# Transposing the softmax's probabilities on VectorE in 32x32 blocks

## The diff under test

The normalised probabilities go into a dense 128x512 tile `pn` in one VectorE operation in place of two. Then eight VectorE transposes, each over 32 partitions and 8 blocks of 32 columns, write the 32x32 blocks of both diagonal 64x64 blocks to their transposed places in `pT`, which now has two buffers, zeroed once. TensorE's 8 transposes into `ps_t` and ScalarE's copy of them to SBUF are gone with their semaphores. The product with the values stays in its step and waits for VectorE's eight transposes; the next exponent waits for one normalisation in place of two.

```diff
--- before.py
+++ after.py
@@ -41,10 +41,6 @@
     return 2 * c + 5
 
 
-def t_slot(c):
-    return 2 * c + 6
-
-
 def o_slot(c):
     return 2 * c + 7
 
@@ -124,8 +120,8 @@
         aoT = sb("aoT", KCH * 512)
         ef = sb("ef", 512, F32)
         eb = sb("eb", 512)
-        pm = sb("pm", 2 * 1024)
-        pT = sb("pT", 1024)
+        pn = sb("pn", 512)
+        pT = sb("pT", 2 * 1024)
         th = sb("th", 2 * 512, F32)
         x1b = sb("x1b", 2 * E)
         boutb = sb("boutb", E, F32)
@@ -160,13 +156,13 @@
         d_load = [sem("d_load%d" % i) for i in range(RING)]
         d_keep = [sem("d_keep%d" % i) for i in range(RING)]
 
-        p_v, p_q, p_k, p_s, p_t, p_o = (sem("p_" + n) for n in ("v", "q", "k", "s", "t", "o"))
+        p_v, p_q, p_k, p_s, p_o = (sem("p_" + n) for n in ("v", "q", "k", "s", "o"))
         p_w, p_xt, p_g, p_u, p_d = (sem("p_" + n) for n in ("w", "xt", "g", "u", "d"))
 
-        a_v, a_q, a_k, a_e, a_t, a_o = (sem("a_" + n) for n in ("v", "q", "k", "e", "t", "o"))
+        a_v, a_q, a_k, a_e, a_o = (sem("a_" + n) for n in ("v", "q", "k", "e", "o"))
         a_th, a_xt = sem("a_th"), sem("a_xt")
 
-        v_init, v_max, v_sub, v_sum, v_rc, v_p = (sem("v_" + n) for n in ("init", "max", "sub", "sum", "rc", "p"))
+        v_init, v_max, v_sub, v_sum, v_rc, v_p, v_t = (sem("v_" + n) for n in ("init", "max", "sub", "sum", "rc", "p", "t"))
         v_st, v_h, v_r1, v_bn1, v_mv1 = (sem("v_" + n) for n in ("st", "h", "r1", "bn1", "mv1"))
         v_nb, v_nf, v_r2, v_bn2, v_mv2, v_n2 = (sem("v_" + n) for n in ("nb", "nf", "r2", "bn2", "mv2", "n2"))
 
@@ -377,26 +373,18 @@
                                       start=True, stop=True)
                 i.then_inc(p_s, 1)
 
-            def transposes(a, c):
+            def attend(a, c):
                 n = NU * a + c
+                o = (n % 2) * 1024
                 if n > 0:
                     tn.wait_ge(a_o, n)
-                tn.wait_ge(v_p, 2 * n + 2)
-                for q in range(8):
-                    o = (n % 2) * 1024 + q * 128
-                    i = tn.transpose(ps_t[:].bitcast(BF16)[:, q * 128:(q + 1) * 128],
-                                     pm[:, o:o + 128], ident[:])
-                i.then_inc(p_t, 1)
-
-            def attend(a, c):
-                n = NU * a + c
-                tn.wait_ge(a_t, n + 1)
+                tn.wait_ge(v_t, 8 * n + 8)
                 for l in range(4):
                     for r in range(2):
                         h = 2 * c + r
                         i = tn.matmul(ps_t[r * 64:r * 64 + 64, l * 128:(l + 1) * 128],
                                       vt[:, l * E + h * 64:l * E + (h + 1) * 64],
-                                      pT[:, (r * 4 + l) * 128:(r * 4 + l + 1) * 128],
+                                      pT[:, o + (r * 4 + l) * 128:o + (r * 4 + l + 1) * 128],
                                       start=True, stop=True)
                 i.then_inc(p_o, 1)
 
@@ -486,9 +474,6 @@
                 c = unit_at(s_slot, j)
                 if c is not None:
                     scores(a, c)
-                c = unit_at(t_slot, j)
-                if c is not None:
-                    transposes(a, c)
                 if j >= 22:
                     project(a, j - 22)
 
@@ -551,16 +536,9 @@
             def exponent(a, c):
                 n = NU * a + c
                 if n > 0:
-                    ac.wait_ge(v_p, 2 * n)
+                    ac.wait_ge(v_p, n)
                 ac.wait_ge(v_sub, 2 * n + 2)
                 ac.activation(out=eb[:], in_=ef[:], func=AF.Exp).then_inc(a_e, 1)
-
-            def transposed(a, c):
-                n = NU * a + c
-                if n > 0:
-                    ac.wait_ge(p_o, n)
-                ac.wait_ge(p_t, n + 1)
-                ac.activation(out=pT[:], in_=ps_t[:].bitcast(BF16), func=AF.Copy).then_inc(a_t, 1)
 
             def attended(a, c):
                 n = NU * a + c
@@ -599,9 +577,6 @@
                 c = unit_at(qk_slot, j)
                 if c is not None:
                     queries_keys(a, c)
-                c = unit_at(t_slot, j)
-                if c is not None:
-                    transposed(a, c)
 
             ac.wait_ge(d_const, 16 * 3)
             ac.wait_ge(v_init, 1)
@@ -629,6 +604,7 @@
             ps8 = ps_s[:].rearrange("p (q m) -> p q m", m=128)
             ef8 = ef[:].rearrange("p (q m) -> p q m", m=64)
             eb8 = eb[:].rearrange("p (q m) -> p q m", m=64)
+            pn8 = pn[:].rearrange("p (q m) -> p q m", m=64)
 
             blocks = ((0, 64), (64, 128))
 
@@ -653,13 +629,19 @@
                 v.wait_ge(v_sum, n + 1)
                 v.reciprocal(ercp[:], esum[:]).then_inc(v_rc, 1)
                 v.wait_ge(v_rc, n + 1)
+                if n > 0:
+                    v.wait_ge(v_t, 8 * n)
+                v.tensor_tensor(pn8, eb8, ercp[:].unsqueeze(2).to_broadcast([128, 8, 64]),
+                                ALU.mult).then_inc(v_p, 1)
+                v.wait_ge(v_p, n + 1)
                 if n >= 2:
-                    v.wait_ge(p_t, n - 1)
-                pm8 = pm[:, (n % 2) * 1024:(n % 2 + 1) * 1024].rearrange("p (q m) -> p q m", m=128)
-                for lo, hi in blocks:
-                    v.tensor_tensor(pm8[lo:hi, :, lo:hi], eb8[lo:hi],
-                                    ercp[lo:hi, :].unsqueeze(2).to_broadcast([64, 8, 64]),
-                                    ALU.mult).then_inc(v_p, 1)
+                    v.wait_ge(p_o, n - 1)
+                pT8 = pT[:, (n % 2) * 1024:(n % 2 + 1) * 1024].rearrange("p (q m) -> p q m", m=128)
+                for lo in (0, 64):
+                    for i in (0, 32):
+                        for k in (0, 32):
+                            v.transpose(pT8[lo + k:lo + k + 32, :, lo + i:lo + i + 32],
+                                        pn8[lo + i:lo + i + 32, :, k:k + 32]).then_inc(v_t, 1)
 
             def gate(s, j):
                 f = MCH * s + j
@@ -745,7 +727,7 @@
 
             v.wait_ge(d_const, 16 * 3)
             v.tensor_scalar_mul(bqkvT[:, 0:KCH], bqkvT[:, 0:KCH], QSCALE).then_inc(v_init, 1)
-            v.memset(pm[:], 0.0).then_inc(v_init, 1)
+            v.memset(pT[:], 0.0).then_inc(v_init, 1)
             v.wait_ge(v_init, 2)
             for j in range(MCH):
                 attention(0, j)
```

## The program it belongs to

```python
def ref_attention(x, W_qkv, W_out, b_qkv, b_out):      # x: 8 x 4096 x 1024
    b, t, e = x.shape; H = 16; HD = 64; L = 64
    q, k, v = split(x @ W_qkv.T + b_qkv, 3); q = q * HD ** -0.5
    qb, kb, vb = (to_blocks(a) for a in (q, k, v))     # b, H, t // L, L, HD
    attn = softmax(einsum('bhnld,bhnmd->bhnlm', qb, kb), axis=-1)
    out = einsum('bhnlm,bhnmd->bhnld', attn, vb)
    return heads_joined(out) @ W_out.T + b_out
def ref_ffn(x):                                        # int32 weights, times 1/127
    return (silu(x @ wg.T) * (x @ wu.T)) @ wd.T        # 1024 -> 3072 -> 1024
x = layernorm(x + ref_attention(x)); x = layernorm(x + ref_ffn(x))
```

## The kernel as it stood

| | |
|---|---|
| time, median of 3 | 1673.47 us (from 1670.53) |
| profiled execution: time, span of slowest core | 1676.14 us, 1674.6 us |
| busy TensorE (matmul) | 1559.3 us, 93% |
| busy VectorE | 830.3 us, 50% |
| busy ScalarE | 423.0 us, 25% |
| chain that ended last | TensorE 88%, DMA 7%, issue 2%, VectorE 1%, ScalarE 1% |
| L387 (transposes) in that chain | 2% of the span |
| L387, who waited for it | ScalarE's copy L563, 128.0 us idle in 64 waits |
| L660 (normalise), 64x512 to 64x512, 128 times | 93.6 us, mean 731 ns |
| L563 (copy of the transposed), 64 times | 65.5 us, mean 1023 ns |

### Its profile

How to read it: one execution, slowest core, us unless ns; L and a number is a source line. 1 busy time by engine, 2 the same in 40 slices (tenths; PEclk the granted TensorE clock), 3 DMA queues, 4 the chain that set the end, 5 groups by cost and what they waited for, 6 DMA issues and landing times.

```text
span 1674.6 us, 24097 instructions; the slowest of 8 cores (1659.3 to 1674.6 us)
## 1 busy us (share of the span) xinstructions
PE 1559.3 (93%) x8448; PEld 720.7 (43%) x8448; DVE 830.3 (50%) x1314; ACT 423.0 (25%) x609; POOL 197.7 (12%) x279
## 2 busy tenths in 40 slices
PE   3758948899999999999999999999999999999997
PEld 1324413344444444444444444444444444444443
DVE  0554524552665446653565436654566526655333
ACT  1332312202331134302342024411342023411110
POOL 1121100222000220013000220013000220002001
PEclk9979978999999999999999999999999999999999
DMA  9883899913443144512344144513334134412411
GB/s 162 173 194 101 168 176 197 222 42 115 138 142 98 50 164 134 163 57 101 127 138 126 51 138 139 159 56 111 128 127 152 38 126 139 139 64 80 157 66 51
DMA packets 55620, 205.55 MB, mean 123 GB/s; under 512 B 6224, under 2 KB 8272, under 8 KB 53456
## 3 DMA queue, kind: packets, MB, share of 16 engines
q1 hardware_dynamic: 37296, 134.80, 23.5%
q0 software_dynamic: 18208, 69.21, 19.3%
HBM read 206.09 MB, written 33.55 MB: 143 GB/s over the span
## 4 chain that ended last, share of the span: by engine, by line
PE 88%; DMA 7%; issue 2%; DVE 1%; ACT 1%; POOL 0%; SPq 0%; POOLq 0%; DVEq 0%; ACTq 0%
PE ps_f L457 37%; PE ps_f L473 20%; PE ps_a L357 13%; PE ps_a L340 7%; PE ps_a L415 6%; DMA ring<-wgu 4%; DMA ring<-wqk_s 2%; PE ps_t L387 2%; DMA wv_s<-wv 1%; PE ps_t L397 1%; PE ps_s L374 1%; PE ps_s L430 1%; ACT pT L563 0%; ACT qk L548 0%; DVE pm L660 0%
## 5 line engine op out<-in xcount | busy, mean ns | idle before, releaser
L457 PE MATMUL ps_f<-x1T,ring 128*128 128x512 bf16 x3072 | 692.6, 380 | 20.3 <-DMA ring<-wgu 18.7
L457 PEld LDWEIGHTS ps_f<-x1T,ring 128*128 128x128 bf16 x3072 | 296.8, 98 | 368.0 <-issue 23.2
L670 DVE SCALAR_TENSOR_TENSOR th<-th,ps_f 128x512 f32<-128x512 f32 x192 | 132.1, 688 | 443.7 <-ACT th L589 441.5
L473 PE MATMUL ps_f<-wd_s,hT 128*128 128x512 bf16 x1536 | 336.3, 379 | 1.0 <-DVE hT L680 1.0
L357 PE MATMUL ps_a<-xT_s,ring 128*128 128x512 bf16 x1024 | 242.9, 392 | 21.8 <-DMA ring<-wqk_s 21.8
L473 PEld LDWEIGHTS ps_f<-wd_s,hT 128*128 128x128 bf16 x1536 | 149.3, 98 | 177.6 <-issue 1.5
L589 ACT ACTIVATE th<-ps_f 128x512 f32<-128x512 f32 x192 | 114.6, 597 | 301.3 <-PE ps_f L457 301.3
L357 PEld LDWEIGHTS ps_a<-xT_s,ring 128*128 128x128 bf16 x1024 | 98.8, 100 | 144.2 <-issue 37.2
L680 DVE TENSOR_TENSOR hT<-th,ps_f 128x512 bf16<-128x512 f32 x192 | 132.1, 688 | 56.9 <-PE ps_f L457 53.6
L340 PE MATMUL ps_a<-wv_s,xT_s 128*128 128x512 bf16 x512 | 118.8, 387 | 28.3 <-DMA wv_s<-wv 28.3
L718 DVE SCALAR_TENSOR_TENSOR x<-ps_f,x 128x512 f32<-128x512 f32 x64 | 44.3, 692 | 189.3 <-PE ps_f L473 189.3
(11 more groups left out here) (41 smaller groups left out, 712.6 us busy)
## 6 DMA issues: line engine op xcount, KB each, us to landing
ring<-wgu_s SPq DMA_DIRECT2D x168, 512.0 KB, 3.6
ring<-wqk_s SPq DMA_DIRECT2D x56, 512.0 KB, 3.3
x<-x POOLq DMA_DIRECT2D x32, 512.0 KB, 5.4
y<-x POOLq DMA_DIRECT2D x32, 512.0 KB, 3.0
ring<-wgu POOLq DMA_DIRECT2D x24, 512.0 KB, 10.3
wgu_s<-ring SPq DMA_DIRECT2D x24, 512.0 KB, 8.7
xT_s<-xT POOLq DMA_DIRECT2D x8, 1024.0 KB, 10.2
wd_s<-wd POOLq DMA_DIRECT2D x6, 1024.0 KB, 32.2
```

The source lines that it names most:

```text
L457: i = tn.matmul(ps_f[:, b:b + 512], w[:, wi * 1024 + k * 128:wi * 1024 + (k + 1) * 128], x1T[:, k * 512:(k + 1) * 512], start=(k == 0), st ...
L473: i = tn.matmul(ps_f[:, b:b + 512], hT[:, m * 512 + l * 128:m * 512 + (l + 1) * 128], wd[:, m * E + half * 512:m * E + (half + 1) * 512], ...
L670: v.scalar_tensor_tensor(t, t, 1.0, ps_f[:, b:b + 512], ALU.add, ALU.mult).then_inc(v_st, 1)
```

## Timing with the edit

Change in run time: +2.2%.

The changed kernel takes 1714.63 us (median of 4, 1708.92 to 1718.55), the kernel before 1673.47 us (median of 3). Some executions of every kernel, one of the four before among them (1949.3 us), fall into a slower state in which the cores of a die show a lower granted clock; every median here is of the other executions. The measured ratio is 1.0225 (95% interval 1.0194 to 1.0257; the two medians alone make 1.0246). The kernel is clearly slower, where 1663 us had been forecast; that it is slower by over 2% is likely, but the interval does not quite settle it.

The account below looks back on a forecast made before the run. TensorE was taken to bound the kernel where the change acts, VectorE the first attention stage after it. From 1673.5 us, 23 us gained and 12 us lost gave 1663 us, range 1645 to 1692.

Parts of the forecast that it names:

- the six mixed stages: Six stages of 8 attention units beside feed-forward steps: TensorE's transposes gone, 48 x 0.46 = 22 us gained.
- stage 0: Stage whose feed-forward weights come in for the first time: 1 us gained, the rest lost to waits for DMA.
- the first attention group: Eight units with no feed-forward to hide behind: VectorE bounds at about 9.4 us a unit, against 7.12; about 12 us lost.
- what the transposes cost VectorE: Each unit: 0.44 to 0.46 us per transpose, 3.6 us for eight; about +3.1 us net; VectorE's pair about 11.5 us.
- what TensorE gains: Steady attention pair of feed-forward steps: without its eight transposes TensorE saves 0.46 us a unit and needs 11.24 us.
- the step that took VectorE's lag to be hidden: Steady pairs: VectorE lags 0.3 us a unit, some 2 us over eight; three accumulators allow about 2.8, TensorE hardly waits.
- The other side: Transpose of 0.55 us or more: VectorE's pair 12.3 us, beyond the lag in every stage; near 1710 us; slower by over 2% 0.13.

## Afterwards

### Why the prediction was wrong

The prediction held that the kernel would fall to 1663 us: 22 us gained in the six mixed stages and 1 us in stage 0, against 12 us lost in the first attention group. It came out at 1714.63 us against 1673.47 us before.

**The main cause of the measured outcome.** At the end of every attention group TensorE's steps become short, as no query and key matmuls are left, while VectorE is already behind and still has the last unit's softmax and eight transposes (3.71 us) ahead of the feed-forward gate that TensorE waits for. TensorE stands still for 3.62 us there and then does the next eight matmuls in 2.9 to 3.8 us instead of 1.89, at a lowered clock. Moving only those eight transposes of the last unit behind the next gates, with every instruction kept, took a mixed stage from 195.75 to 191.35 us and the kernel from 1714.6 to 1684.7 us, 30 of the 41 us that the change had cost. What is left is mainly the 12 us of the first attention group.

**Right: what the transposes cost VectorE.** 0.44 to 0.46 us each was estimated from operations of 512 and 8 elements; measured 436 ns each, 3.71 us for eight. VectorE's pair of steps was put at 11.5 us against TensorE's 11.24; measured 11.6 and 11.25 us.

**Right: what TensorE gains.** 0.46 us a unit was forecast. With half of VectorE's transposes left out, so that VectorE never fell behind, a mixed stage took 188.9 us against 192.0, which makes 0.43 us a unit with the remaining waits taken off. The gain was real; it was lost again.

**Right: the first attention group.** There VectorE alone sets the pace, one unit in about 9.4 us was forecast, 12 us in all. TensorE came to the next stage 12.0 us later in the median of the cores, and taking that group's transposes back to TensorE returned 12.4 us there and 11.7 us of the kernel's time. That it came out to the microsecond has some luck in it: while GpSimd ran its additions, one of the last unit's two normalisations took 4.65 us before instead of 0.70, and its single one took 0.9 to 3.5 us after, some 2 us that no term of the forecast had. The timeline of the changed kernel there, two units 9.45 us apart with no idle time ahead of either:

```profile
80.74 1.41 DVE L615 TENSOR_REDUCE nmax<-ps_s 64x8 f32<-64x512 f32 x2
...
90.19 1.41 DVE L615 TENSOR_REDUCE nmax<-ps_s 64x8 f32<-64x512 f32 x2
```

**Wrong: the step that took VectorE's lag to be hidden.** "It falls behind by 0.3 us a unit, some 2 us over eight, and the three accumulators let it lag by about 2.8 us, so TensorE should hardly wait." The 0.3 us a unit was right. Two other things were wrong. The lag does not start at zero: the first unit's transposes already end 1.0 us behind the moment the next gate could run (tanh result ready at 645.95 us, gate at 647.00). Behind the fifth unit's transposes, against a tanh result ready at 691.1 us, the gate started at 693.62 us, a lag of 2.5 us, and from there TensorE paused in each pair (11.57 us against 11.25):

```profile
690.50 0.60 ACT L567 ACTIVATE th<-ps_f 128x512 f32<-128x512 f32 x1 [1.04 <-PE ps_f L445]
...
693.62 0.69 DVE L652 SCALAR_TENSOR_TENSOR th<-th,ps_f 128x512 f32<-128x512 f32 x1
...
694.45 1.89 PE L445 MATMUL ps_f<-x1T,ring 128*128 128x512 bf16 x8 [0.16 <-DVE th L652]
```

And, above all, the two engines were compared only in a steady pair of steps, which holds query and key matmuls for 3.5 us of TensorE's time. Behind the last unit's scores that piece is missing, TensorE asks for its accumulators 3.5 us sooner, and what VectorE is behind is called in at once: the pause grew from 0.28 to 3.62 us, by about as much as the missing piece. The same relief of VectorE by 3.1 us was worth 1.15 us a stage in the first unit, 3.1 us in the fourth and 3.9 us in the last: what VectorE is behind at the end of the group is what is paid for.

**The sum for a mixed stage**, from 188.6 us (the 192.0 before, less the 3.4 that leaving TensorE's transposes out is worth): on the slowest core 3.62 us at the last unit, 1.3 to 1.7 us of slow matmuls behind it, and 0.6 to 1.1 us in three or four short pauses ahead of it make 5.5 to 6.4 us; measured were 7.1 us (195.75 - 188.6), so 0.7 to 1.6 us a stage is not placed. A part of it is that the slow stretch sometimes lasts longer than eight matmuls: once the next sixteen took 4.46 us instead of 3.62. Over six stages a stage of 195.75 us makes 22 us more than before. Stage 0, which was forecast to gain 1 us, came out 8 us longer in the median. It has the same end of a group: on every core TensorE waits 3.9 to 5.8 us for the gate there. With the transposes of the last unit moved, its median fell by 3.8 us. The rest is open: the cores differ by 14 to 17 us in this stage, and how its waits for weights shifted was not separated.

**The other side had the right engine and the wrong condition.** The prediction's way to 1710 us was a transpose of 0.55 us or more. The time ended there with transposes of 0.436 us, since the end of the group needed no slower transpose to be hit. That this figure and the measured time lie close is luck.

### What to carry to other kernels

When work moves to an engine that is half idle, compare it with that engine's idle time in every kind of step, the last unit of a group and the run-out above all, and not only in the steady pair: an allowance for lag ends where the partner's steps get shorter. An engine that takes its queue in order makes everything behind a long block wait, so put what another engine is waiting for ahead of what is wanted two steps later. Here that order alone was worth 30 us, and the kernel was still 10 us slower than before the change, mainly since the stage that runs without other work to hide behind lost 12 us.

### What the runs showed of the hardware that was not expected

- A wait of 3.6 us cost TensorE more than itself: in the changed kernel the eight matmuls after it took 2.9 to 3.8 us instead of 1.89 in all 48 mixed stages of the eight cores, and the granted clock in such a stretch was 0.57 (1.2 GHz is 0.5). With only the fourth unit of each group put back over TensorE, 20 of 32 such groups of eight took 1.89 us after a wait of 2.76 us and the others 2.3 to 2.9 us; after waits of 3.11 us 7 of 16 took 1.89 us and the others 2.4 to 3.2 us. With only the first attention group put back over TensorE, one group of eight took 1.89 us even after a wait of 3.97 us. So the same wait can have two prices. The Trainium skill ("TensorE: Matmul & The Clock Gate", What's actually happening) says the array's clock is halved after idleness and comes back with activity; the drop here agrees.

- While GpSimd ran four additions over 1024 columns, VectorE's normalisation was held and its transposes were not. The timeline of the changed kernel in the first group:

```profile
114.80 3.71 DVE L643 STREAM_TRANSPOSE pT<-pn 32x256 bf16<-32x256 bf16 x8 [0.17 <-DVE pn L634]
...
116.43 9.23 POOL L244 TENSOR_TENSOR x<-x,boutb 128x1024 f32<-128x1024 f32 x4
...
123.39 2.83 DVE L634 TENSOR_TENSOR pn<-eb,ercp 128x512 bf16<-128x512 bf16 x1 [0.17 <-DVE ercp L630]
126.39 3.71 DVE L643 STREAM_TRANSPOSE pT<-pn 32x256 bf16<-32x256 bf16 x8 [0.17 <-DVE pn L634]
```

  The eight transposes overlap GpSimd's work by 2.1 us and take 3.71 us as ever; the normalisation, 0.69 us elsewhere, takes 2.83 us and ends only 0.6 us after GpSimd does (125.66 us). In the kernel before, the same additions held one normalisation of 0.70 us for 4.65 us on every core. The Trainium skill ("SBUF — State Buffer", SBUF: two separate sides) describes a port pair that a VectorE operation with two SBUF inputs and a GpSimd operation that reads SBUF take by turns, whole instructions long. This trace agrees: the normalisation reads two SBUF tensors, the transposes one.
